# A three-layer transformer on one core: the softmax inverse's store and broadcasts move from ScalarE's queue to SP's, and POOL's first key transfers are split around one of its subtractions

## The edit

`store_inverse` and `spread_inverse` are taken out of ScalarE's program. SP now waits for the reciprocal, stores it, waits for the store, and issues the four broadcasts, all behind the 15 query transfers (and, in the first step of a layer, behind the transfer of `w_up`), before the negated maxima. On POOL, `first_keys` takes the parts to issue: four transfers go before `mlp_low` and `inverse_deviation`, and two behind them.

```diff
--- before.py
+++ after.py
@@ -1333,6 +1333,15 @@
                 sp.dma_start(tile, dram[name][bass.ds(l, 1)].rearrange("l p a c -> (l p) a c")[:, 0:tile.shape[1], :])\
                   .then_inc(s_raw, 16)
 
+            def spread_inverse(it):
+
+                hold(s_inv, it + 1)
+                sp.dma_start(dram["inv_scratch"].rearrange("i (j e) -> (i j) e", e=32), inv_few[:, :]).then_inc(s_inv_st, 16)
+                hold(s_inv_st, 16 * it + 16)
+                for i in range(4):
+                    sp.dma_start(inv_sum[32 * i:32 * i + 32, :, :].rearrange("d h t -> d (h t)"),
+                                 dram["inv_scratch"][i].partition_broadcast(32)).then_inc(s_inv_ld, 16)
+
             def store(it, b):
                 hold(s_x_out, 2 * it + 2 + PRE2)
                 sp.dma_start(dram["out"][b], x_out[:, :, :]).then_inc(s_x_st, 16)
@@ -1362,6 +1371,7 @@
                     stacks(it + 1)
                 if at(b, 0):
                     raw_weights("w_up", up_raw[:, :, :], l, s_up, UP_USES * it + PRE, 0)
+                spread_inverse(it)
                 if after:
                     negated_maxima(it + 1)
                 gate(it, gate_f, 1, s_gate_f, s_down_gated, 2 * it + PRE2)
@@ -1436,7 +1446,7 @@
                 attention_low(0)
                 inverse_deviation(0, 1)
                 pool.wait_ge(s_kinit, 1)
-                first_keys(0, 0)
+                first_keys(0, 0, range(3))
                 last_keys(0, 0)
                 low_weights("w_out", 0)
                 attention_low(1)
@@ -1452,12 +1462,13 @@
                     low_weights("w_up_raw", l, (1,))
                     low_weights("w_up", l, last_layer=last_layer)
                 if after:
-                    first_keys(it + 1, 1 - odd)
+                    first_keys(it + 1, 1 - odd, (0, 1))
                 if before:
                     mlp_low(it - 1)
                 if after_next:
                     inverse_deviation(0, it + 2)
                 if after:
+                    first_keys(it + 1, 1 - odd, (2,))
                     last_keys(it + 1, 1 - odd)
                 if at(b, 0) and before:
                     low_weights("w_out", l)
@@ -1487,11 +1498,11 @@
                     pool.wait_ge(s_proj_gated, 2 * it + t + 1 + PRE)
                     tt(x_one[:, t, :], x_mid[:, t, :], gated[:, t, :], ALU.add).then_inc(s_x_one, 1)
 
-            def first_keys(it, odd):
+            def first_keys(it, odd, parts):
 
                 pool.wait_ge(s_qk_lo, QK_USES * it + QK_USES)
                 pool.sem_inc(s_tick[1], 1)
-                for j in range(3):
+                for j in parts:
                     for par in range(2):
                         head_into_stack(pool, k_stack[:, odd], j, par, K_PARTS[j], slice(0, 5), PAIR + HD * par, slice(0, 5), s_key_a)
 
@@ -1632,17 +1643,6 @@
                 for half in range(2):
                     act.wait_ge(s_o, 2 * it + half + 1)
                     evict(o_att[0][:, half, :], o_full[:, half, :], ACT.Copy).then_inc(s_o_hi, 1)
-
-            def store_inverse(it):
-                act.wait_ge(s_inv, it + 1)
-                act.dma_start(dram["inv_scratch"].rearrange("i (j e) -> (i j) e", e=32), inv_few[:, :])\
-                  .then_inc(s_inv_st, 16)
-
-            def spread_inverse(it, parts):
-                act.wait_ge(s_inv_st, 16 * it + 16)
-                for i in parts:
-                    act.dma_start(inv_sum[32 * i:32 * i + 32, :, :].rearrange("d h t -> d (h t)"),
-                                  dram["inv_scratch"][i].partition_broadcast(32)).then_inc(s_inv_ld, 16)
 
             def gelu(it, n):
                 act.wait_ge(s_up, UP_USES * it + n + 1 + PRE)
@@ -1708,15 +1708,7 @@
                 if before:
                     for n in range(2, UP_USES):
                         gelu(it - 1, n)
-                        if n == 2:
-                            store_inverse(it)
-                        if n == 3:
-                            spread_inverse(it, (0, 1))
-                    spread_inverse(it, (2, 3))
                     load_table(ACT.Exp)
-                else:
-                    store_inverse(it)
-                    spread_inverse(it, range(4))
                 high_o(it)
                 if after_next:
                     attention_modulate(it + 2, (0, 1, 2), None if before else it + 2, it if before else None)
```

## The computation

```python
x = rotate(x, cond)                      # 16 samples x 256 tokens x 288 channels, once, ahead of the layers
for layer in range(3):
    s_a, c_a, g_a, s_m, c_m, g_m = silu(cond) @ W_ada + b_ada
    h = layer_norm(x) * (1 + c_a) + s_a
    q, k, v = h @ W_qkv + b_qkv          # 16 heads of 18
    p = softmax(q @ k.T / sqrt(18))      # per head, 256 x 256, float32
    x = x + g_a * ((p @ v) @ W_proj + b_proj)
    h = layer_norm(x) * (1 + c_m) + s_m
    x = x + g_m * (gelu(h @ W_fc1 + b_fc1) @ W_fc2 + b_fc2)   # 1152 hidden
```

## Baseline

| what | value |
| --- | --- |
| median of 3 runs | 2230.41 us (2229.23 to 2248.46) |
| profiled execution: its own time, its span | 2231.38 us, 2229.5 us |
| PE, PEld | 1974.0 us (89%), 1677.8 us (75%) |
| DVE, ACT, POOL | 1200.8 us (54%), 1173.4 us (53%), 1170.3 us (52%) |
| mean granted TensorE clock | 0.944 of full |
| DMA | 207.62 MB, mean 93 GB/s |

### Profiler output for the unedited kernel

One profiled execution on the slowest core, in us unless ns is written; L12 is line 12 of the kernel. 1 busy time (PEld: TensorE's weight loads), 2 busy tenths in 40 slices (PEclk: granted clock), 3 DMA queues, 4 the chain that ended last, 5 costly groups with the idle time before them and its releaser, 6 DMA issues. The chain is left out here.

```text
span 2229.5 us, 51288 instructions
## 1 busy us (share of the span) xinstructions
PE 1974.0 (89%) x17367; PEld 1677.8 (75%) x17367; DVE 1200.8 (54%) x2735; ACT 1173.4 (53%) x2026; POOL 1170.3 (52%) x1511
## 2 busy tenths in 40 slices
PE   5785699999999998799999999998899999999987
PEld 2554588887887877678887888877788888888876
DVE  6873555455455564555455554564555455454541
ACT  3333455556556555455556556555555556556552
POOL 1003556556556555656556556555756556556543
PEclk9896799999999999899999999999999999999998
DMA  6442423323323233423323333223423323333220
GB/s 184 108 134 83 136 81 97 91 68 105 86 74 105 75 93 101 134 83 95 90 71 106 85 85 95 74 87 98 127 75 94 89 71 104 87 85 96 74 75 24
DMA packets 113215, 207.62 MB, mean 93 GB/s; under 512 B 46212, under 2 KB 62722, under 8 KB 112046
## 3 DMA queue, kind: packets, MB, share of 16 engines
q1 hardware_dynamic: 62766, 127.30, 20.0%
q0 software_dynamic: 25296, 49.71, 7.8%
q10 hardware_dynamic: 25040, 29.18, 4.8%
HBM read 99.51 MB, written 20.82 MB: 54 GB/s over the span
## 5 line engine op out<-in xcount | busy, mean ns | idle before, releaser
L2084 DVE TENSOR_REDUCE maxima<-scores 128x4 f32<-128x1024 f32 x384 | 455.9, 1219 | 548.1 <-PE scores L1836 548.1
L1899 PE MATMUL mlp_ps<-h_mlp,w_up 128*128 128x256 f32 (+1 forms) x3024 | 413.8, 290 | 30.0 <-POOL h_mlp L1396 25.5
L1899 PEld LDWEIGHTS mlp_ps<-h_mlp,w_up 128*128 128x128 f32 (+1 forms) x3024 | 375.5, 191 | 68.5 <-issue 51.0
L1396 POOL TENSOR_TENSOR hidden<-g_full,hidden 128x512 fp32r<-128x512 f32 (+1 forms) x240 | 281.0, 1179 | 272.5 <-ACT hidden L1658 272.2
L1750 PE MATMUL mlp_ps<-w_down,hidden 128*128 128x288 f32 x2592 | 421.6, 319 | 0.0
L1610 ACT ACTIVATE probs<-scores 128x1024 f32<-128x1024 f32 x384 | 372.2, 1023 | 84.0 <-PE scores L1860 80.7
L1750 PEld LDWEIGHTS mlp_ps<-w_down,hidden 128*128 128x128 f32 x2592 | 389.5, 207 | 12.3 <-issue 0.2
L1284 POOL DMA_DIRECT2D k_stack<-qk x576 | 315.4, 556 | 154.9 <-DVE qk L2060 145.4
L1396 POOL TENSOR_TENSOR o_att<-o_full,o_att 128x512 fp32r<-128x512 f32 x96 | 121.8, 1290 | 350.0 <-ACT o_att L1634 350.0
L1657 ACT ACTIVATE g_full<-mlp_ps 128x512 f32<-128x512 f32 (+1 forms) x240 | 133.4, 556 | 186.2 <-PE mlp_ps L1899 107.2
L1634 ACT ACTIVATE o_att<-o_full 128x512 fp32r<-128x512 f32 x96 | 59.2, 632 | 273.1 <-DVE o_full L2096 273.1
(11 more groups left out here) (230 smaller groups left out, 2692.4 us busy)
## 6 DMA issues: line engine op xcount, KB each, us to landing
q_stack<-qk SPq DMA_DIRECT2D x288, 90.0 KB
k_stack<-qk POOLq DMA_DIRECT2D x288, 90.0 KB, 2.8
inv_sum<-inv_scratch ACTq DMA_DIRECT2D x192, 128.0 KB, 2.6
k_stack<-qk POOLq DMA_DIRECT2D x288, 54.0 KB, 3.0
x_mid<-out_x SPq DMA_DIRECT2D x48, 288.0 KB, 4.3
out_x<-x_out SPq DMA_DIRECT2D x48, 288.0 KB, 3.2
x_in<-out_x SPq DMA_DIRECT2D x47, 288.0 KB, 3.9
q_stack<-qk SPq DMA_DIRECT2D x144, 54.0 KB
```

What stands on the lines that cost most here:

```text
L1396: tt(out, full, high.bitcast(F32), ALU.subtract).then_inc(signal, 1)
L1899: last = mm(up_bank[n % 2][:, (m % 2) * T:(m % 2 + 1) * T], w[:, m * P:(m + 1) * P], h, start=count == 0, stop=count == 6)
L2084: nc.vector.tensor_reduce(out=maxima[:, :, :, u].rearrange("p q r -> p r q"), in_=scores[u % 2][:, :, :, :], axis=AX.X, op=ALU.max).then_i ...
```

## On the chip

Change in run time: -4.8%.

The changed kernel takes 2129.36 us in the median (2128.79 to 2130.86, 4 runs) against 2236.28 us before (2229.23 to 2248.46, 4 runs). The ratio is 0.9517, with a 95% interval of 0.9469 to 0.9566. The profiled execution took 2129.39 us, its span is 2127.5 us.

The account below looks back on a forecast made before the run. The prediction took TensorE to bound the kernel, through its idle stretches and its clock. Its terms summed as 2230 - 72 (gap) - 20 (split) - 35 (clock) + 12 (`w_up`) = 2115 us, 8 in 10 between 2080 and 2170.

Parts of the forecast that it names:

- The main cause: ScalarE's hold at the inverse's store and two broadcasts delay GELU 3 and the last GELU; `down` on TensorE waits 1.57 us.
- the forecast's 2 us: Without the wait for the reciprocal and the two broadcasts behind GELU 3, ScalarE ends about 2 us sooner in a step.
- The gap ahead of the down projection: TensorE's wait at the start of `down` for the last GELU, 76.5 us in 48 steps, should close: 72 us gained.
- The clock: TensorE's halved clock seems to follow the idle time before `down`; closing that gap gains 35 of 58 us in 48 steps.
- The split of POOL's key transfers: Two key issues fewer ahead of `mlp_low`, about 1.1 us, cover most of `up(0)`'s 25.5 us of waits: 20 us gained.
- The broadcasts behind `w_up`: In a layer's first step the broadcasts queue behind the transfer of `w_up`: 3 times about 4 us, 12 us lost.
- The strongest rival: Broadcasts on SP land 5 us later behind query traffic, TensorE idles 2.5 us a step more: 2260 us; slower by over 1%: 0.06.

## Review

### Why the prediction was right on the main cause and wrong on the split

**The main cause was as forecast.** ScalarE issued the inverse's store between two GELUs and stood there until DVE's reciprocal existed, then issued broadcasts ahead of the last GELU; TensorE's down projection waited for that GELU, 76.5 us in 48 steps. With the move to SP alone, 118.6 us went (2238.0 to 2119.4 us), and that wait fell to 2.0 us. With the transfers left on ScalarE but placed behind the last GELU the kernel took 2120.4 us, the same. So the cause is the wait and the issues in the middle of an in-order engine's work, and not the queue. Between the start of the reciprocal and GELU 4, the last one, the kernel before has these rows, besides the store at 1029.97 and the start of GELU 3 at 1030.49:

```profile
1029.60 0.34 DVE L2089 RECIPROCAL inv_few<-sums 128x32 f32<-128x32 f32 x1
...
1030.98 0.59 ACT L1658 ACTIVATE hidden<-mlp_ps 128x512 fp32r<-128x512 f32 x1
...
1031.42 0.80 ACTq L1644 DMA_DIRECT2D inv_sum<-inv_scratch  x2
...
1032.40 0.38 ACT L1657 ACTIVATE g_full<-mlp_ps 128x256 f32<-128x256 f32 x1 [0.83 <-issue]
```

The issues weigh more here than the wait. GELU 3 starts 1.2 us after its matmuls end, and 0.1 us after with the move alone; about 0.6 us of the difference is the wait for the reciprocal and 0.5 us the store's issue. GELU 4 starts 0.8 us after GELU 3 ends, behind two broadcasts, where it has no idle time with the move alone. These are medians over the steps, they make the forecast's 2 us, and no run took the wait and the issues apart. The Trainium skill, "DMA: Bandwidth & Descriptors", section "Anatomy of one DMA — SWDGE (gpsimd) path", says that a transfer's semaphore wait happens on the issuing sequencer before dispatch; the trace agrees, as ScalarE's next GELU started only at 1030.49, behind the issue at 1029.97. The profile put that idle time down to TensorE, whose matmuls had ended near 1029.3.

**The gap ahead of the down projection, forecast at 72 us, was sized well.** The wait itself fell by 74.5 us. With the gap filled by matmuls whose results nobody reads the kernel took 2190.0 us, with it closed by the move alone 2119.4 us: 70.6 us.

**The clock, forecast at 35 us, came out at 48 us by the medians.** With TensorE kept at work in the gap, and the down projection starting as late as it did, the kernel took 2190.0 instead of 2238.0 us: 48.0 us are the clock alone, 33 to 55 us by the interval of the ratio, which still holds the 35. In the profiled execution of the kernel before, one of the faster ones, the slow matmuls behind the gap cost 39.6 us. I took 35 of the 58 us that the mean clock of 0.97 makes in 48 steps, as I doubted that all dips came behind that gap. In the middle of the span they did: it shows 1.00 in the filled kernel and in the changed one. The Trainium skill, "TensorE: Matmul & The Clock Gate", section "Part 1: The HAM clock gate", says that the throttled state is the default and "activity releases the throttle". The trace agrees: 0.50 behind 1.57 us of standing still, and so in 28 of 46 steps, 1.00 in the same place with matmuls in it.

**The split of POOL's key transfers, forecast at 20 us of gain, cost 10 us: here a step failed.** The step was that two key issues fewer ahead of the subtraction `mlp_low`, which the MLP's first matmuls wait for, cover most of these waits. They did cover them (25.5 us to 6.3 us), but I followed the two issues only to where they left from and not to where they went. They lengthen POOL's later run of key transfers from six to eight, right ahead of the moment at which ScalarE stores the softmax's sums. That store took 4.7 us to land in the median instead of 3.7 us, ScalarE waited 108.7 us for it instead of 57.2 us, and TensorE's last group of `up`, `up(4)`, waited 25.1 us for GELU 2. Without the split the kernel took 2119.4 us instead of 2129.4 us, and ScalarE's wait was 56.0 us. The two kernels ran in different rounds, and by their ratios to the kernel before the difference is some 7 us. With two of the twelve key transfers left out, the kernel with the split took 2103.7 us and the one without it 2115.4 us, so the split pays by the medians once fewer keys stand ahead of the store. The split's worth also hangs on the gap. Put alone on the kernel before it took 45.4 us off (2238.0 to 2192.6 us): it moved part of the idle time away from the start of the down projection, and slow matmuls followed only 6 of its 46 starts instead of 28. That is clock that the move gains anyway, so the two gains don't add. The Trainium skill, "DMA: Bandwidth & Descriptors", section "Queues, rings and completion order", says that a semaphore's increment lands only after every earlier write from that DMA engine, across its queues; this fits a small store on ScalarE's queue that is held by POOL's keys. The runs show that the wait grows with the keys ahead of the store: 19.2 us in all with 216 KB of them a step, 56.0 with 324, 82.9 with 396 and 108.7 with 504. By which of the chip's mechanisms, none of them tells.

**The broadcasts behind `w_up`, forecast at 12 us of loss, cost about 4 us at most.** The kernel with the inverse on SP's queue and the one with it on ScalarE's, behind the GELUs, differ by 1 us overall, in the other direction. Summed over the steps around the three layer starts, the one with SP's queue is about 4 us longer in single profiles. In the first steps of the second and third layer its last broadcast is issued 11.2 and 11.7 us after the reciprocal, with ScalarE's queue 9.3 us after. `normalise` waited for the broadcasts 22.3 us in 7 steps there and 19.2 us in 8 with ScalarE's queue, against 14.7 us in 4 before: the broadcasts come late in some steps, on either queue.

**The strongest rival**, broadcasts that land some 5 us late on SP's queue, did not come: the last one was issued 3.7 us after the reciprocal began, in the median, 3.6 us before, and they landed 2.7 us after issue, 2.6 us before.

The sum of 2115 us therefore missed by 14 us, and that it missed by so little is in part luck: the split was 30 us to the bad side, the clock some 13 and `w_up` about 8 to the good side, the gap about right, and the kernel before, with more runs, some 6 us above the 2230 it started from.

### What to carry to other kernels

Look for transfers that an in-order compute engine issues between its operations: what counts is the wait ahead of them and every issue together, here 2 us a step, and the profile may put the wait down to another engine. Moving them behind the work that others wait for was worth as much here as another engine's queue. When an issue is moved later on one queue, look at what other small transfers go out in the stretch it moves into, and price an idle gap of TensorE with the clock that follows it: here 48 us (33 to 55) on top of 71.

### What was not expected of the hardware

- A gap of 1.57 us, once in a step of 41 us, was followed by a granted clock of 0.50 for some 3.5 us in 28 of 46 steps, 1.4 us lost each in the mean. With POOL's key transfers split and nothing else changed, these waits still made 94.1 us instead of 104.9 us, but in most steps in two pieces, 0.26 and 1.03 us in one of them; the slow clock then followed in 6 of 46 steps.
- The dips do not come in every step of the same gap: steps of 39.4 and of 40.9 us, both with a gap of 1.56 us, stand side by side in the kernel before. Its times spread from 2221.6 to 2252.4 us; those of the kernel with the filled gap from 2189.4 to 2193.9 us. That the dips make this spread is likely, not shown.
- The store of the sums, 16 KB, is sensitive to POOL's key transfers ahead of it, even where the last of them is issued 0.6 us sooner than the store: it landed in at most 2.7 us with 216 KB of keys in the run ahead of it, in 3.6 us with 324, 4.2 us with 396 and 4.7 us with 504, in the median.
